# Causal attention with split products: V's bound taken in the second row, and the first parts of rotated q and k copied by GpSimd

## The edit

The bound's product moves from step 6 of an even head to step 1, and is written to column 511 of the S buffer of that step (the scores of step 1 take columns 0 to 255 and the projection columns 512 to 1023); the waits for X go. VectorE reads it ahead of the masked scores of that step and makes the scales at its end. weigh moves from step 3 of the even head to step 5 of the odd head before. The first parts of q and k of all heads but the first are copied out of `rot` by GpSimd rather than ScalarE, right before GpSimd's subtraction.

```diff
-    bound_psum, fold_psum = X[:, GQ - 1:], X[:, 0:DIM]
+    fold_psum = X[:, 0:DIM]
+    def bound_psum(pair):
+        return X[:, GQ - 1:] if pair == 0 else row_psum(2 * pair - 2, 1)[:, GQ - 1:GQ]
...
 GpSimd:
                     if project and 3 <= s < 7 and n >= 0:
                         c = s - 3
-                        pool.wait_ge(rot_hi, n_four(m, c))
+                        pool.wait_ge(rot_done, n_four(m, c))
                         half = slice((c // 2) * GQ, (c // 2 + 1) * GQ)
                         q = QK[1 - par]
+                        nc.gpsimd.tensor_copy(q[:, c % 2, 0, half], rot[:, c, :]).then_inc(rot_hi, 1)
+                        pool.wait_ge(rot_hi, n_four(m, c))
                         nc.gpsimd.tensor_tensor(q[:, c % 2, 1, half], rot[:, c, :],
                                                 q[:, c % 2, 0, half].bitcast(F32),
                                                 ALU.subtract).then_inc(rot_lo, 1)
...
 ScalarE:
-                    if project and 3 <= s < 7:
+                    if project and n < 0 and 3 <= s < 7:
                         c = s - 3
                         half = slice((c // 2) * GQ, (c // 2 + 1) * GQ)
                         act.wait_ge(rot_done, n_four(m, c))
                         copy(QK[nxt][:, c % 2, 0, half], rot[:, c, :]).then_inc(rot_hi, 1)
...
 VectorE:
+            def take_bound(pair):
+                dve.wait_ge(bounded, pair + 1)
+                wait(dve, scaled, 3 * pair)
+                nc.vector.tensor_scalar(bound[:, :], bound_psum(pair), 1e-30, 1.0 / UP, ALU.max, ALU.mult
+                                        ).then_inc(scaled, 1)
             def scale_up(pair):
                 at = slice(pair % 2, pair % 2 + 1)
-                dve.wait_ge(bounded, pair + 1)
-                nc.vector.tensor_scalar(bound[:, :], bound_psum, 1e-30, 1.0 / UP, ALU.max, ALU.mult
-                                        ).then_inc(scaled, 1)
                 dve.wait_ge(scaled, 3 * pair + 1)
                 nc.vector.reciprocal(v_up[:, at], bound[:, :]).then_inc(scaled, 1)
-                dve.wait_ge(scaled, 3 * pair + 2)
...
                         dve.wait_ge(scored, n_scored(n, s))
+                        if makes_v(n) and par == 0 and s == 1:
+                            take_bound((n >> 1) + 1)
                         masked_scores(n, s)
...
-                    if own and makes_v(n) and par == 0 and s == 6:
+                    if own and makes_v(n) and par == 0 and s == 1:
                         scale_up((n >> 1) + 1)
...
-                    if own and makes_v(n) and par == 0 and s == 3:
-                        weigh((n >> 1) + 1)
+                    if par == 1 and s == 5 and makes_v(n + 1):
+                        weigh((n + 3) >> 1)
...
 TensorE:
             def bound_of(pair):
                 pe.wait_ge(weighed, pair + 1)
-                if pair == 1:
-                    pe.wait_ge(v_lo, n_v_all(0))
-                elif pair > 1:
-                    pe.wait_ge(added, n_added(2 * pair - 2, 0))
                 for t in range(KT):
-                    last = mm(bound_psum, ones[:, :], bprod[:, t:t + 1], start=t == 0, stop=t == KT - 1)
+                    last = mm(bound_psum(pair), ones[:, :], bprod[:, t:t + 1], start=t == 0, stop=t == KT - 1)
                 last.then_inc(bounded, 1)
...
 output(nn, i):
-                elif i == 1 and makes_v(nn):
-                    pe.wait_ge(scaled, 3 * (nn >> 1) + 4)
...
 scores(s), before its products:
+                    if makes_v(n) and par == 0 and s == 1:
+                        bound_of((n >> 1) + 1)
...
-                    if own and makes_v(n) and par == 0 and s == 6:
-                        bound_of((n >> 1) + 1)
```

More of the change, by code:

```diff
@@ L712, in weigh @@
                                         ).then_inc(weighed, 1)
+            def take_bound(pair):
[3 more added lines that the diff above has]
+                                        ).then_inc(scaled, 1)
             def scale_up(pair):
                 at = slice(pair % 2, pair % 2 + 1)
-                dve.wait_ge(bounded, pair + 1)
-                nc.vector.tensor_scalar(bound[:, :], bound_psum, 1e-30, 1.0 / UP, ALU.max, ALU.mult
-                                        ).then_inc(scaled, 1)
                 dve.wait_ge(scaled, 3 * pair + 1)
                 nc.vector.reciprocal(v_up[:, at], bound[:, :]).then_inc(scaled, 1)
-                dve.wait_ge(scaled, 3 * pair + 2)
-                nc.vector.tensor_scalar(pv_down[:, pair % 3:pair % 3 + 1], bound[:, :], 1.0 / UP, None, ALU.mult).then_inc(scaled, 1)
+                nc.vector.tensor_scalar(pv_down[:, pair % 3:pair % 3 + 1], bound[:, :], 1.0 / UP, None, ALU.mult
+                                        ).then_inc(scaled, 1)
             dve.wait_ge(bias_in, 16)
@@ L788, in run @@
                     if n < 0 and s == 4:
+                        take_bound(0)
                         scale_up(0)
@@ L1141, in values @@
                     elif n == 1 and i == 0:
-                        pe.wait_ge(scaled, 4)
+                        pe.wait_ge(v_lo, n_v_all(0))
                     elif n > 0:
```

## The program it belongs to

```python
q = proj(Wq, bq) * scale
k = proj(Wk, bk)
v = proj(Wv, bv)
q = apply_rotary(pos, q)      # t * cos + rotate_half(t) * sin
k = apply_rotary(pos, k)
sim = einsum('bhid,bhjd->bhij', q, k)
sim = where(causal, -max, sim)
attn = softmax(sim)
out = einsum('bhij,bhjd->bhid', attn, v)
x = _layernorm(x + out @ Wo + bo)
x = _layernorm(x + ffn(x))
```

## Baseline

| | before |
|---|---|
| time, median of 3 runs | 1923.18 us (1920.52 to 1923.53) |
| profiled execution | 1920.36 us |
| its span | 1918.6 us |
| PE busy | 1778.1 us, 93% |
| DVE busy | 1573.9 us, 82% |
| ACT busy | 1591.1 us, 83% |
| POOL busy | 1246.2 us, 65% |
| granted TensorE clock, mean | 0.99 |

### Profiler output for the unedited kernel

One profiled execution on the slowest core, in us unless ns is written; L12 is line 12 of the kernel. 1 busy time (PEld: TensorE's weight loads), 2 busy tenths in 40 slices (PEclk: granted clock), 3 DMA queues, 4 the chain that ended last, 5 costly groups with the idle time before them and its releaser, 6 DMA issues. The chain is left out here.

```text
span 1918.6 us, 33748 instructions
## 1 busy us (share of the span) xinstructions
PE 1778.1 (93%) x10464; PEld 1406.3 (73%) x10464; DVE 1573.9 (82%) x3748; ACT 1591.1 (83%) x2910; POOL 1246.2 (65%) x1041
## 2 busy tenths in 40 slices
PE   6899999989999999999999999999999999989997
PEld 5677777767777777767777777777777776768886
DVE  6788888888888888888888888888888888876886
ACT  6888888888899888889988899888898988863443
POOL 4667776677666667776767766677766666624554
PEclk8999999999999999999999999999999999989999
DMA  3655565556555656565555655765656775550001
GB/s 97 157 110 111 110 130 114 112 117 134 113 114 116 137 116 110 111 145 116 117 114 104 133 114 114 138 131 115 115 104 110 158 131 100 98 121 12 23 23 34
DMA packets 638257, 210.01 MB, mean 109 GB/s; under 512 B 609408, under 2 KB 622208, under 8 KB 636672
## 3 DMA queue, kind: packets, MB, share of 16 engines
q1 hardware_dynamic: 614400, 165.91, 45.2%
q10 hardware_dynamic: 23680, 41.95, 7.3%
HBM read 48.40 MB, written 8.39 MB: 30 GB/s over the span
## 5 line engine op out<-in xcount | busy, mean ns | idle before, releaser
L848 DVE SCALAR_TENSOR_TENSOR planes<-S,recip,planes 128x128 f16<-128x128 f32 (+7 forms) x512 | 417.3, 815 | 94.0 <-ACT planes L657 91.2
L657 ACT ACTIVATE planes<-S,recip 128x128 f16<-128x128 f32 (+7 forms) x512 | 379.0, 740 | 129.8 <-DVE recip L899 115.9
L423 POOL TENSOR_TENSOR swap<-swap,sin_t 128x512 f32<-128x512 f32 x256 | 331.3, 1294 | 190.4 <-ACT swap L665 190.2
L648 ACT ACTIVATE S<-p_row,neg_max 128x128 f32<-128x128 f32 (+7 forms) x512 | 380.0, 742 | 51.7 <-DVE neg_max L838 44.5
L838 DVE CUSTOM_DVE_ANT_0 p_row<-S,mask_row 128x128 f32<-128x128 f32 (+7 forms) x512 | 385.1, 752 | 27.8 <-PE S L1112 26.3
L417 POOL TENSOR_TENSOR rot<-rot,swap 128x512 f32<-128x512 f32 x252 | 323.0, 1282 | 72.4 <-DVE rot L889 69.8
L665 ACT ACTIVATE swap<-S,bqk 64x512 f32<-64x512 f32 x512 | 349.8, 683 | 18.7 <-DVE wmax L706 5.9
L1112 PE MATMUL S<-QKA 128*128 128x512 f32 (+4 forms) x1152 | 262.7, 355 | 5.0 <-DVE rot L889 4.5
L1112 PE MATMUL S<-QKB 128*128 128x512 f32 (+4 forms) x1152 | 259.6, 352 | 2.6 <-DVE planes L848 2.2
L439 POOL TENSOR_TENSOR QKA<-rot,QKA 128x512 fp32r<-128x512 f32 x124 | 160.1, 1291 | 122.3 <-ACT QKA L491 122.1
L1063 PE MATMUL O<-PT,VB 128*128 128x512 f16 (+3 forms) x1152 | 217.6, 330 | 22.8 <-issue 14.2
(11 more groups left out here) (129 smaller groups left out, 2931.2 us busy)
## 6 DMA issues: line engine op xcount, KB each, us to landing
w_raw<-in_w_heads ACTq DMA_DIRECT2D x64, 256.0 KB, 2.7
wv_raw<-in_w_heads ACTq DMA_DIRECT2D x32, 256.0 KB, 3.5
PT<-planes SPq DMA_TRANSPOSE x512, 3.4
wo_raw<-in_wo_heads ACTq DMA_DIRECT2D x32, 256.0 KB, 3.8
attn_d<-resid ACTq DMA_DIRECT2D x4, 1024.0 KB, 6.7
x_raw<-in_x_cols SPq DMA_DIRECT2D x3, 1024.0 KB, 5.9
resid<-in_x_rows ACTq DMA_DIRECT2D x3, 1024.0 KB, 5.4
resid<-in_x_rows SPq DMA_DIRECT2D x2, 1024.0 KB, 6.7
```

What stands on the lines that cost most here:

```text
L423: nc.gpsimd.tensor_tensor(swap[:, c, :], swap[:, c, :], sin_t[:, half], ALU.mult).then_inc(sin_done, 1)
L648: nc.scalar.activation(row_psum(n, s)[:, 0:cols], p_row[:, k % 2, 0:cols], ACT.Exp, bias=neg_max[:, s:s + 1], scale=-1.0, accum_out=row_su ...
L657: nc.scalar.activation(row_halves(n, s)[:, 0], row_psum(n, s)[:, 0:cols].rearrange("p (j q) -> p j q", q=P), ACT.Copy, scale=recip[:, s:s ...
L848: nc.vector.scalar_tensor_tensor(halves_of[:, 1], row_psum(n, s)[:, 0:cols].rearrange("p (j q) -> p j q", q=P), recip[:, s:s + 1], halves_ ...
```

## On the chip

Run time went down by 2.2%.

The changed kernel takes 1880.55 us (median of 4 runs, 1876.37 to 1881.54), beside 1921.85 us for the kernel before in the same session: ratio 0.9784, 95% interval 0.9771 to 0.9797, or 41 us less.

A forecast was written before the change was run, and what follows sets the result against it. The prediction took TensorE, busy 93% of the span, as the bound, so only removing its stalls counted. Its terms, -36 - 12 + 28 - 6 = -26 us, gave about 1897 us, range 1868 to 1916.

The forecast's parts named there:

- The bound's wait of 1.2 us a pair goes: In each even head, TensorE's wait for VectorE to empty X before the bound's products disappears: about 36 us gained.
- Weigh out of the fourth row (step 3) of even heads: TensorE's output product no longer waits for V's last low part, delayed by weigh on VectorE: 0.4 us a pair, 12 us gained.
- Weigh in the sixth row (step 5) of odd heads: VectorE has almost no idle time there, so attention output's low part comes later at next head's start: 28 us lost.
- The copies return 6 us: ScalarE, rid of a 0.62 us copy, returns perhaps 0.2 us a pair; its 156 us lost mostly turn idle.
- A GpSimd copy takes at most 1.29 us and is off the path: 252 copies add 325 us to GpSimd's 1246 us, under the span; q and k halves are wanted a row or more later.
- The way to be slower: GpSimd copies over 2 us or holding up VectorE's SBUF operations delay q, k and weigh: about 1945 us; slower 0.11.

## Afterwards

### Why the direction was right and the reasons mostly were not

The main cause of the 41 us is the move of the copies of q and k out of ScalarE's order just ahead of its exponentials and evictions. With this move alone the kernel took 1897.05 us where the kernel before took 1922.77 (ratio 0.9874); with everything but this move, 1922.23 (0.9999); with both, 1880.55 (0.9784). The forecast was 1897 us, within 1868 to 1916.

- **The bound's wait of 1.2 us a pair goes, which gains 36 us.** It went, but taken as gain this step failed. TensorE waited at the bound because VectorE emptied X late, and VectorE alternates with ScalarE through each row of scores. Relieved of this wait, TensorE came earlier to the next place where it needs them, its first product of a head with V. With the bound's and weigh's moves but the copies left on ScalarE, the wait there grew from 26.0 to 99.8 us and the time did not change. With the bound alone freed of X, in step 6 as before, 11 us were gained of 36.
- **Weigh out of the fourth row (step 3) of even heads lets the output product start, 12 us.** TensorE's wait before the output product fell from 19.0 to 0.2 us. As with the first, that did not make the kernel faster by itself: both waits were gone in the kernel that took 1922.23 us.
- **Weigh in the sixth row (step 5) of odd heads gives back 28 us.** The mechanism was right, the size too large: with weigh in step 3 of the odd head rather than step 5 the changed kernel took 1863.56 us, 16 to 17 us less, and TensorE's wait at the start of most even heads went from 1.57 to 0.57 us. Not foreseen was the 0.5 us ahead of odd heads, where no weigh stands. It fits what comes back of the bound's wait (with the bound alone freed of X it was 1.0 us).
- **The copies return 6 us, and the rest of ScalarE's time turns into idle time.** This was the costly error, one of size. The prediction had the copy ahead of the output's last eviction in view and took 0.2 us a pair of heads for it. With the copies on ScalarE and the rest of the change made, the exponential of step 7 began 1.13 us after its maximum was ready, in odd and in even heads; in the changed kernel it was 0.61 us. The 0.52 us between are the copy's place in ScalarE's queue. That delay passes to the reciprocal, the probabilities and the next maximum; 0.52 us in each of the 63 heads would be 33 us, by this estimate. In step 4 of an even head the exponential began 1.34 us after its maximum, 0.52 us of it the copy, but there it cost little: with only the copies of steps 5 and 6 moved to GpSimd the kernel took 1886.18 us, 36 of the 42 us. Place cost more than load: with all copies still on ScalarE, but each between the exponential and the probabilities, where ScalarE had waited 0.42 us for the reciprocal, the kernel took 1891.54 us, 31 us less than with the copies after the probabilities (1922.23), with ScalarE busy 1575.9 us beside 1589.0. The last 11 us to the change stay unassigned. ScalarE lost 123.0 us of busy time and not the 156 of the prediction, and most of it did turn idle: its waits for the maximum rose from 44.5 to 134.8 us.
- **A GpSimd copy takes at most 1.29 us and is off the path.** Right: it took 0.61 us (median 612 ns for 512 columns), 252 of them, and GpSimd is busy 1392.9 us of 1879.7. All that TensorE waited for the subtractions behind these copies is one wait of 2.0 us, of its weight load. The Trainium skill, page GPSIMD Engine Reference, section "Engine selection", says that GpSimd is about twice as slow as VectorE on two inputs, and roughly at line rate on one; the trace agrees on two inputs, where a subtraction of 128x512 took 1288 ns on GpSimd and 688 ns on VectorE (medians in the changed kernel); the one-input copy of this size took 612 ns on GpSimd and 621 ns on ScalarE (in the kernel before), and VectorE made none, so that no run shows its rate on one input beside GpSimd's.
- **The way to be slower, that GpSimd's copies take over 2 us or hold up VectorE on SBUF operands,** did not come about. weigh's product of two columns took 1083 ns (median) in the changed kernel, but 904 ns already before it; the long ones ended with a GpSimd operation on two inputs. Beside a copy it was held only once in the changed kernel, and took 290 ns. The up to 0.9 us a pair (1083 beside 161 ns) are part of what weigh's place costs, not of what the copies cost.

So the sum of -26 us lies near the measured -41 us to a good part by luck, for errors that partly cancel. Its terms for the bound and weigh come to -20 us (-36, -12, +28), and that part made alone changed nothing (1922.23 beside 1922.77 us); 6 us stood for copies that were worth 26 alone and 42 on top of the rest. The two moves also help each other: the bound and weigh, worth nothing alone, brought 16.5 us once the copies were moved (1897.05 to 1880.55 us). A reading that fits, not tested by itself: with the chain of ScalarE and VectorE shortened, less of what the freed TensorE gains is taken back at the head's start (64.8 us beside 99.8).

One part is not accounted by pairs of the steady stretch. They are 1.03 us shorter, which over 31 pairs makes 32 of the 41 us. In the first quarter pairs took 52.3 us before (even heads started at 187.16 and 239.48) and 50.5 us after (133.59 and 184.07). Those pairs have the products that fold V's bias in, with 0.85 us of TensorE in an odd head. After the change they are hidden: TensorE's wait at the next even head is 0.86 us there and 1.57 us later. About 7 such pairs make 6 us more. The last 3 us weren't followed.

### What to carry to other kernels

When TensorE waits for the same two engines at several places, the sum of one of those waits is not what removing it brings: follow the engine that it waits for, and see whether it comes any earlier. In a loop in which two engines hand each row back and forth, look at each engine's queue order and at what stands between the moment an operand is ready and the instruction that uses it; a small filler belongs where its engine waits anyway, or on a third engine. New work for VectorE belongs in a step where it idles, and away from two-input work of GpSimd if it reads two SBUF operands itself.

### What was not expected of the hardware

A VectorE operation on two SBUF inputs of only two columns took 160 ns in some places and over 1200 ns in others (median 1083 ns in the changed kernel), and the long ones ended with a GpSimd operation that had begun just before: started at 990.24 us and 1.20 us long, beside an addition started at 990.15 and 1.27 us long. Beside a longer GpSimd operation of 2.38 us it took 2.14 us (829.81 and 830.06 us in the kernel before); beside a GpSimd copy of 0.61 us, 0.29 us (380.56 and 380.90 us in the changed kernel). Where it began 0.04 us ahead of a GpSimd subtraction it took 160 ns (weigh in step 3 of the odd head). With weigh there the median was 161 ns. The Trainium skill, GPSIMD Engine Reference, section "Key points", says that GpSimd shares its SBUF interfaces with VectorE, with contention for VectorE's instructions with two SBUF inputs; the trace agrees, and shows it as a wait for all that is left of the GpSimd operation. VectorE's operations beside it that read PSUM kept their times: the product of the cosine table with a PSUM bank took 750 ns before and after, though GpSimd's busy share rose from 65 to 74%.
